# A graph layer and a gated feed-forward layer: node-row transfers issued as two, and the main pass written out

### What does this kernel compute?

```python
edge_index = jnp.stack([src, dst])
x = x + gnn(layernorm(x), edge_index)     # biases left out here
x = x + ffn(layernorm(x))

def gnn(x, edge_index):
    dst, nbr = edge_index
    agg = segment_sum(x[nbr], dst, 50000)
    cnt = segment_sum(ones(50000), dst, 50000)
    return x @ W1.T + (agg / maximum(cnt, 1)[:, None]) @ W2.T

def ffn(x):        # 256 -> 256 -> 128 -> 256 shared; four experts 256 -> 128 -> 64 -> 256
    gates = softmax(x @ gW)
    topv, topi = top_k(gates, 2)
    return shared_mlp(x) + sum(experts(x)[topi] * softmax(topv))
```

### What was edited?

Each of the five kinds of node-row transfer (load of `x`, stores of `y` and `z`, load of `y`, store of the output) is issued as two, one of partitions 0 to 111 and one of partitions 112 to 124. Both parts raise the same semaphore, and the waits count 32 for a group in place of 16. The usual copy of the main pass is written out for all 100 groups; the loop of four groups remains for SP and DVE in the copy that serves edge tables of more than one round, with these inputs not run.

```diff
--- before.py
+++ after.py
@@ -42,6 +42,8 @@
 DX = D + 2
 FILL = 800
 NFILL = NROW * ROW // (P * FILL)
+SPLIT = (slice(0, 112), slice(112, SP_))
+LOAD = 16 * len(SPLIT)
 L1_BANKS = (0, 1, 4, 5, 0, 1)
 S_ORDER = (2, 3, 0, 1)
 PARTS = ((0, 0), (1, 0), (0, 1))
@@ -216,7 +218,8 @@
                                 sp.wait_ge(a_y, 2 * (g - 4) + 2)
                                 sp.wait_ge(a_stats, NS * (g - 4) + NS)
                                 sp.wait_ge(a_xn, NS * (g - 4) + NS)
-                            sp.dma_start(xs[:, g % 4], x_v[g]).then_inc(s_x[g % 4], 16)
+                            for r in SPLIT:
+                                sp.dma_start(xs[r, g % 4], x_v[g][r]).then_inc(s_x[g % 4], 16)
                         sp.dma_start(ei[:, 0], src).then_inc(s_src, 16)
                         sp.dma_start(io16[:], iota16).then_inc(s_c0, 16)
                         load_x(0)
@@ -249,14 +252,16 @@
                         sp.dma_start(tie_sb[:], tie).then_inc(s_cst, 16)
                         for g in range(NG):
                             sp.wait_ge(a_y, 2 * g + 2)
-                            sp.dma_start(y_v[g], ys[:, g % 2]).then_inc(s_y[g % 2], 16)
+                            for r in SPLIT:
+                                sp.dma_start(y_v[g][r], ys[r, g % 2]).then_inc(s_y[g % 2], 16)
                             if g + 4 < NG:
                                 load_x(g + 4)
                             sp.wait_ge(a_z, 2 * g + 2)
-                            sp.dma_start(z_v[g], zs[:, g % 2]).then_inc(s_z[g % 2], 16)
+                            for r in SPLIT:
+                                sp.dma_start(z_v[g][r], zs[r, g % 2]).then_inc(s_z[g % 2], 16)
                         for h in range(2):
-                            sp.wait_ge(s_y[h], 16 * (NG // 2))
-                            sp.wait_ge(s_z[h], 16 * (NG // 2))
+                            sp.wait_ge(s_y[h], LOAD * (NG // 2))
+                            sp.wait_ge(s_z[h], LOAD * (NG // 2))
 
                     @block.gpsimd
                     def _(pool):
@@ -302,7 +307,7 @@
                             dve.wait_ge(s_c, count[0])
 
                         def stats(g):
-                            dve.wait_ge(s_x[g % 4], 16 * (g // 4 + 1))
+                            dve.wait_ge(s_x[g % 4], LOAD * (g // 4 + 1))
                             if g >= 4:
                                 dve.wait_ge(a_rs, g - 3)
                                 dve.wait_ge(a_nbr, g - 3)
@@ -337,7 +342,7 @@
                         def y_half(g, j):
                             dve.wait_ge(a_yz, NS * g + 2 * j + 2)
                             if g >= 2:
-                                dve.wait_ge(s_y[g % 2], 16 * (g // 2))
+                                dve.wait_ge(s_y[g % 2], LOAD * (g // 2))
                             dve.tensor_tensor(ys[:, g % 2, 2 * j:2 * j + 2, :],
                                               bank[2 + j][0:SP_, :]
                                               .rearrange("p (s d) -> p s d", s=2),
@@ -571,7 +576,7 @@
                         def z_half(g, j):
                             act.wait_ge(a_yz, NS * g + 2 * j + 2)
                             if g >= 2:
-                                act.wait_ge(s_z[g % 2], 16 * (g // 2))
+                                act.wait_ge(s_z[g % 2], LOAD * (g // 2))
                             act.copy(zs[:, g % 2, 2 * j:2 * j + 2, :],
                                      bank[4 + j][0:SP_, :].rearrange("p (s d) -> p s d", s=2))\
                                .then_inc(a_z, 1)
@@ -1190,9 +1195,9 @@
                                   ALU.max).then_inc(S["deg_ready"], 1)
                 dve.wait_ge(S["deg_ready"], g.n(1, 1))
                 dve.reciprocal(inv_deg[:], deg[:]).then_inc(S["inv_ready"], 1)
-                dve.wait_ge(s_yl[g.h], g.half(16))
+                dve.wait_ge(s_yl[g.h], g.half(LOAD))
                 if g.c >= U:
-                    dve.wait_ge(s_store[g.u], (g + -U).quarter(16))
+                    dve.wait_ge(s_store[g.u], (g + -U).quarter(LOAD))
                 wait_alone(dve, S["inv_ready"], g.n(1, 1))
                 if more:
                     wait_alone(dve, s_agf, g.n(NS, NS))
@@ -1296,7 +1301,8 @@
             def load_y(sp, g):
                 if g.c >= 2:
                     wait_alone(sp, S["x1_ready"], (g + -2).n(NS, NS))
-                sp.dma_start(y_sb[g.h][:], g.of(y_v)).then_inc(s_yl[g.h], 16)
+                for r in SPLIT:
+                    sp.dma_start(y_sb[g.h][r], g.of(y_v)[r]).then_inc(s_yl[g.h], 16)
 
             def load_more(sp, g):
                 if g.c:
@@ -1313,7 +1319,8 @@
                     load_y(sp, i + 4)
                 if i.exists():
                     wait_alone(sp, S["out_ready"], i.n(2, 2))
-                    sp.dma_start(i.of(out_v), x1_sb[i.u][:]).then_inc(s_store[i.u], 16)
+                    for r in SPLIT:
+                        sp.dma_start(i.of(out_v)[r], x1_sb[i.u][r]).then_inc(s_store[i.u], 16)
                 if (i + 5).exists():
                     load_table(sp, i + 5)
 
@@ -1350,7 +1357,11 @@
                     pool.tensor_tensor(l2_rstd[:], l2_var[:], half_neg[0:SP_, 0:NS],
                                        ALU.pow).then_inc(S["l2_rstd_ready"], 1)
 
-            def steps(run, eng):
+            def steps(run, eng, loop=False):
+                if not loop:
+                    for c in range(-3, NG):
+                        run(eng, G(0, c))
+                    return
                 for c in range(-3, U):
                     run(eng, G(0, c))
                 with eng.Fori(0, NG // U - 3) as k:
@@ -1382,9 +1393,9 @@
                                 load_table(e, G(0, 2))
                                 return
                             step_sync(e, i, more)
-                        steps(run, sp)
+                        steps(run, sp, more)
                         for h in range(U):
-                            sp.wait_ge(s_store[h], 16 * (NG // U))
+                            sp.wait_ge(s_store[h], LOAD * (NG // U))
                     either(sp, program)
 
                 @block.gpsimd
@@ -1410,7 +1421,7 @@
                     def program(more):
                         def run(e, i):
                             step_vector(e, i, more)
-                        steps(run, dve)
+                        steps(run, dve, more)
                     either(dve, program)
 
                 @block.scalar
```

### What did one profiled run look like?

The page is one execution under the profiler, slowest core; times in us unless marked ns, Lnnn a source line. Parts: engine busy times, 40 slices in busy tenths (PEclk is TensorE's granted clock), DMA queues, the critical chain, the costliest instruction groups (busy, mean ns, idle before and its releaser), DMA issues.

```text
span 4294.2 us, 71441 instructions
## 1 busy us (share of the span) xinstructions
PE 3542.1 (82%) x22640; PEld 3207.5 (75%) x22640; DVE 2572.8 (60%) x7146; ACT 1854.2 (43%) x3285; POOL 2128.6 (50%) x1604
## 2 busy tenths in 40 slices
PE   5766665665556564999999999999999999999998
PEld 4665555555555563988888888888888888888897
DVE  5554444443222223777777777777777777777775
ACT  2332332332222221555555555555555555555554
POOL 0003444444444455655555655555555555555561
PEclk9887788777777776999999999999999999999999
DMA  4323333333333332211111111111111111111110
GB/s 145 108 102 93 92 95 94 91 92 102 100 103 102 103 105 62 68 62 60 61 61 59 61 62 63 60 60 61 61 59 60 63 63 62 59 61 61 60 63 25
DMA packets 120631, 324.80 MB, mean 76 GB/s; under 512 B 40370, under 2 KB 43662, under 8 KB 120389
## 3 DMA queue, kind: packets, MB, share of 16 engines
q1 hardware_dynamic: 83588, 267.28, 17.9%
q0 software_dynamic: 36800, 54.95, 6.8%
HBM read 175.10 MB, written 160.90 MB: 78 GB/s over the span
## 4 chain that ended last, share of the span: by engine, by line
PE 51%; issue 5%; DVE 3%; ACT 2%; POOL 1%; DVEq 0%; DMA 0%; ACTq 0%; POOLq 0%
PE acc L983 15%; PE acc L954 9%; PE acc L1034 8%; PE acc L964 6%; PE acc L966 5%; PE acc L1047 3%; PE acc L1007 2%; PE acc L999 1%; ACT h1f L1069 1%; PE acc L1030 1%; PE acc L993 1%; POOL e_oh L1336 0%; DVE x_sb L1284 0%; DVE x_sb L1200 0%; ACT h_hi L1076 0%
## 5 line engine op out<-in xcount | busy, mean ns | idle before, releaser
L1336 POOL TENSOR_SCALAR e_oh<-iota_sb,tab 128x500 fp32r<-128x500 f32 x500 | 762.8, 1536 | 438.9 <-PE acc L966 438.8
L1325 POOL DMA_INDIRECT rows<-z_d,tab x500 | 593.5, 1187 | 634.1 <-issue 577.5
L983 PE MATMUL acc<-x1T_hi,wl_hl 128*128 128x500 f32 x2400 | 680.4, 395 | 12.4 <-ACT h1f L1069 10.1
L640 PE MATMUL acc<-w_hl,xT_hi 128*125 128x256 f32 x3200 | 684.4, 325 | 0.0
L310 DVE BATCH_NORM_STATS2 a_st<-xs 125x6 f32<-125x256 f32 x400 | 140.5, 414 | 892.1 <-DMA xs<-in_x 892.1
L640 PEld LDWEIGHTS acc<-w_hl,xT_hi 128*125 128x125 f32 x3200 | 583.0, 234 | 3.6
L575 ACT COPY zs<-acc 125x512 f32<-125x512 f32 x200 | 117.2, 586 | 1079.6 <-DMA z_d<-zs 779.3
L269 POOL TENSOR_TENSOR a_rstd<-a_var,half_neg 125x4 f32<-125x4 f32 x100 | 120.9, 1209 | 895.5 <-DVE a_var L317 895.5
L279 POOL DMA_INDIRECT tab_d<-pair,idx x400 | 481.1, 1203 | 117.4 <-issue 115.9
L964 PE MATMUL acc<-e_hi,e_oh 128*125 128x258 f32 x2000 | 484.7, 284 | 55.8 <-POOL e_oh L1336 55.8
L983 PEld LDWEIGHTS acc<-x1T_hi,wl_hl 128*128 128x128 f32 x2400 | 439.6, 189 | 116.5 <-ACT h1f L1069 25.0
(11 more groups left out here) (141 smaller groups left out, 6996.1 us busy)
## 6 DMA issues: line engine op xcount, KB each, us to landing
xs<-in_x SPq DMA_DIRECT2D x100, 500.0 KB
y_d<-ys SPq DMA_DIRECT2D x100, 500.0 KB
z_d<-zs SPq DMA_DIRECT2D x100, 500.0 KB
y_sb<-y_d SPq DMA_DIRECT2D x100, 500.0 KB
out<-x_sb SPq DMA_DIRECT2D x100, 500.0 KB
rows<-z_d,tab POOLq DMA_INDIRECT x500
tab_d<-pair,idx POOLq DMA_INDIRECT x400
tab_d<-fill SPq DMA_DIRECT2D x10, 400.0 KB, 7.0
```

The costliest lines, as they stand in the source:

```text
L640: mm = pe.matmul(o, (xT_hi, xT_lo)[a][:, g % 2, f, cols_], w12_hl[:, w, f, wt], start=b == 4 and n == 0, stop=n == 5)
L983: mm = pe.matmul(bank[L1_BANKS[t]][:, 0:GN], wl1_hl[:, w, f, t * P:(t + 1) * P], (x1T_hi, x1T_lo)[a][:, f, :], start=n == 0, stop=n == 5)
L1325: pool.indirect_dma_start(out=rows[g.h][:, q, :], out_offset=None, in_=z_d, in_offset=bass.IndirectOffsetOnAxis(ap=tab[g.h][:, q * ROW:q * ...
L1336: pool.tensor_scalar(e_oh[:, q, :], iota_sb[:], tab[g.h][:, q * ROW + 1:q * ROW + 2].bitcast(F32), None, ALU.is_equal).then_inc(S["e_oh_re ...
```

### What were the times without the change?

| part of the profile | value |
|---|---|
| profiled execution, its own time | 4295.77 us |
| span of its trace | 4294.2 us |
| mean granted TensorE clock | 0.915 |
| PE busy | 3542.1 us (82%) |
| DVE busy | 2572.8 us (60%) |
| POOL busy | 2128.6 us (50%) |
| ACT busy | 1854.2 us (43%) |
| hardware DMA queue | 83588 packets, 267.28 MB |
| traffic in the first 15 of 40 slices | 91 to 145 GB/s |
| traffic in slices 16 to 39 | 59 to 68 GB/s |

### Did it help?

Run time went down by 15.1%.

The changed kernel takes 3642.95 us (median of 4 runs, 3641.88 to 3644.25) where the kernel before takes 4290.8 us beside it: a ratio of 0.8491, 95% interval 0.8476 to 0.8505. The profiled execution took 3641.88 us.

A forecast was written before the change was run, and what follows sets the result against it. The prediction took transfers on five full DMA engines to bound the first pass, and PE the main pass. It summed 4288 - 600 (first pass) - 30 (loop written out) to about 3660 us, range 3560 to 3800 us.

The forecast's parts named there:

- transfers bound the first pass: First pass: a group takes 15.4 us while PE is busy only 9.2 us; DVE waits 833 us for loads.
- the five engines were full: First pass: 125 rows dealt as 25 to each of five DMA engines, which are then full.
- a DMA share of 0.31: First pass: DMA engines busy to a share of 0.31 to 0.37; 0.31 of sixteen is five.
- PE would bound the pass next: First pass after the split: PE needs 9.2 to 10.6 us a group, taken as 10 us with waits between engines.
- the pass would fall by 600 us: First pass: from about 1630 us to 1030 us, as 39 to 35 groups in 600 us become 60.
- faster transfers bring nothing in the main pass: Main pass: held by PE, busy 588 of 600 us, so faster transfers gain nothing.
- the loop's passages cost 20 to 50 us: Main pass: writing out removes 21 passages between rounds, where PE stood some 1.5 to 2.6 us each; 20 to 50 us less.
- The feared slower side: Both passes: same five engines, doubled fixed costs, PE stalled for instructions; some 0.5 us a group more, 4390 us; chance 0.04.

### Why was the prediction right, and where its reasons were not?

The time, 3642.95 us, lies close to the forecast of 3660 us and inside the range. The main cause is the spreading of the transfers of the first pass over more DMA engines: it alone took 575 us out of that pass (from 1691.5 to 1116.5 us, trace to trace), and the split without the written-out main pass brought the kernel from about 4290 to 3667.68 us. Point by point:

- That transfers bound the first pass, and that 125 rows lie as 25 on each of five engines, was right: the trace of the kernel before has five rows (4 KB each, one partition's share of a group) under way at once for 64 to 74% of the time. Cut at 63, with 38 rows on the fullest engine (63 rows over nine engines, 62 over two), the kernel became slower than unsplit, 4665.69 us; cut at 75, with ten, it took 3705.85 us against 3642.95 us with eight.
- That the five engines were full was nearly right: the hardware queue, which carries SP's transfers, kept 4.7 of them busy from 1000 to 1600 us, but 4.2 from 400 to 1000 us. What held the pass where they had room was a chain through one buffer: DVE's result, the store of `y`, the load issued behind it, DVE's statistics of the new rows. From issue of the store to the statistics it took 12.82 us before and 7.12 us after; that the chain set the pace there rests on these intervals, for the unsplit kernel without it was not run. The prediction got its five from a DMA share of 0.31, which is not in the rows it names (0.35 and 0.37; the trace has 0.31 from 100 to 400 us only), and those shares hold POOL's own queue as well (8.3% and 7.5%).
- That PE would bound the pass next, at 10 us a group, had the right number for the wrong reason, which is luck. A group takes some 10.1 us (91.14 MB in 600 us at 1.536 MB a group), but PE is busy only 488.92 of 600 us, because the same chain still holds. With the load issued ahead of the store, and nothing else changed, the kernel took 3501.39 us.
- That the pass would fall by 600 us was off by 25 us: 575. The prediction took some 16 us a group down to 10; at the 15.4 us that it had worked out just before, 100 groups would have given 540 us.
- That faster transfers bring nothing in the main pass holds only for the written-out one, where whole transfers in that pass cost 6 us at most (3649.07 us). With the loop kept, splitting them took 54 us off (3721.54 to 3667.68 us), since it halved DVE's stand, the time that DVE idles at the loop's jump at the end of each round: from 5.0 to 2.4 us.
- That the loop's passages cost 20 to 50 us was too small: the time from PE's first block of the main pass to the end fell by 78.9 us, 3.8 us for each of 21 passages, and with whole transfers in that pass the loop by itself cost 72 us. The step that failed priced a passage by PE's visible waits alone, where the time between two starts of PE's blocks had to be taken. At one round's end they lie 28.4 us apart (2312.64 to 2341.06 us) in place of 25.2 us. That it was DVE that stood, 4.9 us each time, the prediction saw but did not count: with the loop left in DVE alone the kernel took 3714.36 us, with it in all engines but DVE 3647.03 us. DVE's next instructions come in one packet that waits behind the load of `y`: it starts 3.6 us after DVE's branch, and with the load split 1.0 us after it.
- The two errors, 25 us too much and 49 us too little, partly cancelled, so the closeness of the total is in part luck. The feared slower side didn't come: the written-out main pass had no stall for instructions on PE's path, with PE busy 600 of 600 us.

The 50 us that either edit brings alone have one cause: a shorter stand of DVE at each round's end. The loop's removal takes all of it, the split of the load of `y` half of it.

### What carries over to other kernels?

Count how many DMA engines a transfer's partitions are dealt out to: a hardware queue whose share stays just under a low fraction (here 26 to 29% of sixteen engines, where five would be 31%) while an engine waits for loads asks for another cut, and what counts is the rows on the fullest engine. Before an engine, or the DMA throughput, is named as the next bound, look for a closed chain through a buffer, and issue the load ahead of a store that nobody waits for as soon. Price a loop by the distance between two starts of the bounding engine's work, and look which engine stands at the jump and what large transfer is under way just then.

### What did the runs show of the hardware that was not expected?

- A transfer cut into two parts that deal badly (63 and 62 partitions) is worse than one of 125: 4665.69 against about 4290 us.
- Store and load in series took 0.17 us (from 16 to 50 rows) and 0.18 us (from 50 to 76) for each further row of 4 KB on the fullest engine, where its packets took 0.19 us a row on average, in the kernel before and in the kernel cut at 63 alike.
- DVE's stand at the loop's jump depended on the form of a load already under way: 5.0 us with 125 partitions whole (104.4 us in 21), 2.4 us with 112 and 13 (49.7 us in 21). The packet with DVE's next instructions started 3.65 us after its branch in the one and 1.0 us in the other. PE's own jump cost nothing that the times show.
